# A four-layer graph network: the adjacency also given turned, its fp32r tiles loaded from DRAM

### What does this kernel compute?

```python
s = (x @ Wq.T + bq) * D**-0.5 @ (x @ Wk.T).T + (1 - adj) * -10000.0
x = layernorm(x + softmax(s) @ (x @ Wv.T + bv))
x = layernorm(x + leaky(((adj / adj.sum(-1, keepdims=True)) @ x) @ W.T + b, 0.01))
# layer 2: four heads of 32 columns, e = leaky(s_i + s_j, 0.2), softmax over i where adj > 0
x = layernorm(x + einsum('bijh,bihd->bjhd', alpha, Wh))
# layer 3: A1 = adj + I, d = rsqrt(A1.sum(-1))
x = layernorm(x + (A1 * d[:, :, None] * d[:, None, :]) @ x @ B)
```

### Which lines change?

The host also gives `adj_turned`, the adjacency with its last two axes exchanged, in fp32. Each graph's 4 MB of it are first copied by one DMA from DRAM to DRAM (`copy_turned`, issued by ScalarE's queue), and SyncE's queue loads them as eight 512 KB tiles into one new buffer `wide`, once for layer 1 and once for layer 3; a tile is loaded again when its products of the use before are done. The DMA transposes and `widen` are gone; GpSimd adds the diagonal of layer 3 tile by tile in fp32. The fp16 adjacency has one buffer, loaded after the last use of the graph before; the masks are loaded separately into `maskb` once the scores of the graph before are done, and ScalarE turns them into masks in place, all eight in a row. The head matrices have three buffers. The weights of v come with those of q and k.

```diff
+    adj_turned_flat = adj_turned.rearrange("b m n -> b (m n)").rearrange("b (a c) -> b a c", a=P)
     out_v = out.rearrange("b (t p) d -> b p t d", p=P)
     sj_dram = nc.dram_tensor("sj_rows", (H, N), F32).ap()
+    turned_dram = nc.dram_tensor("adj_turned_copies", (NB, N, N), F32).ap()
+    turned_flat = turned_dram.rearrange("b m n -> b (m n)").rearrange("b (a c) -> b a c", a=P)
+    turned_v = turned_dram.rearrange("b (t p) n -> b p t n", p=P)
...
-        adjs = [sb(f"adj{p}", [P, T, N], F16) for p in range(2)]
-        adjT = sb("adjT", [P, T, N], F16)
-        wide_low = sb("wide_low", [P, T // 2, N], F32R)
+        adj16 = sb("adj16", [P, T, N], F16)
+        wide = sb("wide", [P, T, N], F32R)
...
-        cmat = sb("cmat", [P, 2, T, N], F16)
-        OLDER_T = {"full": cmat[:, 1, :, :], "last": adjs[NB % 2][:, :, :]}
...
-        C_OF = [cmat[:, 1, :, :], cmat[:, 0, :, :], maskb[:, :, :], cmat[:, 0, :, :]]
-        C_LAST = [cmat[:, 0, :, :], cmat[:, 1, :, :], adjT[:, :, :], maskb[:, :, :]]
+        cmat = sb("cmat", [P, 3, T, N], F16)
+        C_OF = [cmat[:, 0, :, :], cmat[:, 1, :, :], cmat[:, 2, :, :], cmat[:, 0, :, :]]
+        C_LAST = [cmat[:, 0, :, :], cmat[:, 1, :, :], cmat[:, 2, :, :], maskb[:, :, :]]
...
+        def nth_load(agg, g):
+            return max(0, 2 * g.base - 1) if agg == "agg1" else min(2 * g.base + 2, 2 * NB - 1)
+        def last_use(n):
+            if n == 0:
+                return "agg1", Graph(0)
+            if n == 2 * NB - 1:
+                return "agg3", Graph(NB - 1)
+            return ("agg1", Graph((n + 1) // 2)) if n % 2 else ("agg3", Graph((n - 2) // 2))
...
-            load(qkb_s[:, :], qkb, qk_in)
+            load(first_weights[:, :], wq_wk_wv_bq, qk_in)
             for t in range(T):
                 if t == T // 2:
-                    load(late_weights[:, :], wv_w1_b3, wv_in)
+                    load(late_weights[:, :], w1_b3, late_in)
                     load(x0[:, :, :], x_v[0], x_in)
...
-            def turn_adj(g):
...
+            def load_wide(agg, g):
+                n = nth_load(agg, g)
+                sp.wait_ge(copied, g.count(16, 16))
                 for t in range(T):
-                    if g.base == 0:
-                        sp.wait_ge(rowsums, t + 1)
-                    elif t % 4 == 0:
-                        sp.wait_ge(adj_in[g.parity][t // 4], adjs_loaded(g))
-                    sp.dma_start_transpose(adjT[:, :, t * P:(t + 1) * P], adjs[g.parity][:, t, :]).then_inc(turned, 16)
-            def turn_older(kind, o):
-                if kind == "last":
-                    sp.wait_ge(c_made, o.count(H * T))
-                    sp.wait_ge(full["mask"], o.count(2))
-                    sp.wait_ge(turned_older, o.count(16 * 6))
-                    sp.wait_ge(turned_last, o.count(16 * 2))
-                else:
-                    sp.wait_ge(full["c"], o.count(2 * H, 2))
-                for t in range(T):
-                    sp.dma_start_transpose(OLDER_T[kind][:, :, t * P:(t + 1) * P], adjs[o.parity][:, t, :])\
-                        .then_inc(turned_older if t < 6 else turned_last, 16)
+                    if n > 0 and t < T - 1:
+                        sp.wait_ge(wide_used, (T - 1) * (n - 1) + t + 1)
+                    elif n > 0:
+                        used, of = last_use(n - 1)
+                        sp.wait_ge(full[used], of.count(2, 2))
+                    sp.dma_start(wide[:, t, :].bitcast(F32), turned_v[number(g)][:, t, :]).then_inc(wide_in[t], 16)
             def step(kind, g):
                 o = g.before()
-                if kind != "last":
-                    turn_adj(g)
-                if kind == "last":
-                    turn_older(kind, o)
-                if kind != "first":
+                following = Graph(g.base + 1)
+                if kind == "first":
+                    load_wide("agg1", g)
+                else:
                     spread_sj(o)
                     for h in ROWS[kind]:
-                        if kind == "full" and h == 2 and (g.base > 1):
-                            store(o.before())
                         fetch_sj(kind, o, h)
-                if kind == "last":
+                if o.base >= 1:
                     store(o.before())
-                if kind != "last" and (g.base < NB - 1):
+                if kind != "last" and following.base < NB:
                     sp.wait_ge(full["st"], g.count(T, T))
-                    sp.dma_start(xT[:, :], xTl[number(Graph(g.base + 1))]).then_inc(xT_in, 16)
+                    sp.dma_start(xT[:, :], xTl[number(following)]).then_inc(xT_in, 16)
                     sp.wait_ge(y_made[0], g.count(2, 2))
-                    sp.dma_start(x0[:, :, :], x_v[number(Graph(g.base + 1))]).then_inc(x_in, 16)
+                    sp.dma_start(x0[:, :, :], x_v[number(following)]).then_inc(x_in, 16)
                 if kind == "full":
-                    turn_older(kind, o)
+                    load_wide("agg3", o)
+                if kind != "last" and following.base < NB:
+                    load_wide("agg1", following)
+                elif kind == "full":
+                    load_wide("agg3", g)
...
+            def load_masks(g):
+                pool.wait_ge(full["st"], g.before().count(T, T))
+                load_adj(g, maskb, mask_in)
...
-            pool.wait_ge(guarded, T // 2)
-            load_adj(Graph(1))
...
-            def add_diagonal(kind, g):
...
+            def add_diagonal(g, tiles):
+                for t in tiles:
+                    pool.wait_ge(wide_in[t], 16 * (nth_load("agg3", g) + 1))
+                    diagonal = wide[:, t, t * P:(t + 1) * P]
+                    pool.tensor_tensor(diagonal, diagonal.bitcast(F32), identf[:, :], ALU.add).then_inc(diag_added, 1)
             def step(kind, g):
                 o = g.before()
+                following = Graph(g.base + 1)
                 if kind != "last":
                     bias_x0(g)
-                if kind == "last":
-                    pool.wait_ge(normed[1], o.count(2, 2))
-                    add_diagonal(kind, o)
                 if kind != "first":
                     split_values(kind, o)
                     if kind == "last":
                         rstd_of(3, o.before())
                 if kind != "last":
-                    rstd_of(0, g)
+                    rstd_of(0, g, [0])
+                    if following.base < NB:
+                        load_masks(following)
+                    rstd_of(0, g, [1])
                     degree_of(g)
-                if kind != "first":
-                    if kind == "full":
-                        add_diagonal(kind, o)
+                if kind == "last":
+                    add_diagonal(o, range(T))
                     rstd_of(2, o)
-                    if o.base < NB - 2:
-                        pool.wait_ge(full["mask"], o.count(2, 2))
-                        pool.wait_ge(c_made, o.count(H * T, H * T))
-                        load_adj(Graph(o.base + 2))
+                if kind == "full":
+                    rstd_of(2, o, [0])
+                    add_diagonal(o, range(0, 2))
+                    rstd_of(2, o, [1])
+                    add_diagonal(o, range(2, T))
+                    pool.wait_ge(full["mask"], o.count(2, 2))
+                    pool.wait_ge(c_made, o.count(H * T, H * T))
+                    load_adj(g, adj16, adj_in)
...
+            def copy_turned(g):
+                if g.base > 0:
+                    act.wait_ge(copied, g.count(16))
+                act.dma_start(turned_flat[g.base], adj_turned_flat[g.base]).then_inc(copied, 16)
             def make_maskb(g, tiles):
                 for t in tiles:
-                    if t % 4 == 0:
-                        act.wait_ge(full["st"], g.before().count(T, t + 4))
-                    if t == 0 and (g.base > 1):
-                        act.wait_ge(full["c"], g.before().count(2 * H, -2))
+                    if t == 0:
+                        act.wait_ge(guarded, g.before().count(T, T))
                         act.wait_ge(degrees, g.before().count(4))
                     if t % 4 == 0:
-                        act.wait_ge(adj_in[g.parity][t // 4], adjs_loaded(g))
-                    act.activation(maskb[:, t, :], adjs[g.parity][:, t, :], ACT.Copy, bias=-NEG, scale=NEG,
+                        act.wait_ge(mask_in[t // 4], g.count(16))
+                    act.activation(maskb[:, t, :], maskb[:, t, :], ACT.Copy, bias=-NEG, scale=NEG,
                                    accum_out=rowacc[g.parity][:, t:t + 1]).then_inc(maskb_made, 1)
             def take_sums(name, g, dst, halves=range(2)):
                 for c in halves:
                     act.wait_ge(full[name], g.count(2, c + 1))
                     act.activation(dst[:, c * 512:(c + 1) * 512], Z[:, c, :], ACT.Copy).then_inc(read[name], 1)
-            def widen(kind, g, agg, tiles):
...
+                    copy_turned(g)
                 else:
```

(135 more changed lines are left out.)

1 line of the change is left out of this document (removed).

### What does the profiler show before the change?

The page is one execution under the profiler, slowest core; times in us unless marked ns, Lnnn a source line. Parts: engine busy times, 40 slices in busy tenths (PEclk is TensorE's granted clock), DMA queues, the critical chain, the costliest instruction groups (busy, mean ns, idle before and its releaser), DMA issues.

```text
span 852.7 us, 25431 instructions
## 1 busy us (share of the span) xinstructions
PE 809.3 (95%) x10877; PEld 671.9 (79%) x10877; DVE 707.8 (83%) x1639; ACT 619.2 (73%) x736; POOL 295.4 (35%) x309
## 2 busy tenths in 40 slices
PE   7988999999999999999999999999999999996895
PEld 3764799867997689867998679976899679983894
DVE  5439887999889987989979898799879989796985
ACT  3755784987769785787768878597757977676862
POOL 0222541336223432326313362144423253135502
PEclk9999999999999999999999999999999999999898
DMA  7953127570459326491474704884154912760110
GB/s 277 180 118 68 57 76 102 105 145 23 113 93 155 95 77 108 68 174 50 125 103 83 167 1 126 102 140 109 51 126 58 192 52 75 89 114 26 51 29 25
DMA packets 167136, 83.69 MB, mean 98 GB/s; under 512 B 136656, under 2 KB 153808, under 8 KB 167024
## 3 DMA queue, kind: packets, MB, share of 16 engines
q1 hardware_dynamic: 159488, 66.87, 38.9%
q0 software_dynamic: 7392, 14.68, 9.8%
q10 hardware_dynamic: 144, 0.52, 0.2%
HBM read 58.85 MB, written 4.33 MB: 74 GB/s over the span
## 4 chain that ended last, share of the span: by engine, by line
PE 79%; DVE 12%; issue 4%; ACT 3%; DMA 1%; POOL 1%; SPq 0%; POOLq 0%; DVEq 0%; ACTq 0%
PE ring L1333 19%; PE Z L1297 13%; PE ring L1263 13%; PE ring L1310 11%; PE Z L1350 11%; PE ring L1257 3%; DVE ring L815 2%; PE ring L1366 2%; PE ring L1198 2%; PE ring L1182 1%; ACT steps L682 1%; DVE cmat L868 1%; DVE x L993 1%; DVE meanvar L889 1%; DMA late_weights<-in_wv_w_b_dram 1%
## 5 line engine op out<-in xcount | busy, mean ns | idle before, releaser
L682 ACT ACTIVATE steps<-sjrow,steepsi 128x1024 bf16<-128x1024 f32 x256 | 275.0, 1138 | 90.4 <-DVE cmat L868 70.2
L868 DVE TENSOR_TENSOR cmat<-steps,adj 128x1024 f16<-128x1024 bf16 x184 | 156.7, 897 | 34.4 <-PE ring L1333 21.4
L1297 PEld LDWEIGHTS Z<-vv,probs 128*128 128x128 f32 x1024 | 123.1, 192 | 21.4 <-issue 17.2
L1333 PE MATMUL ring<-vparts,cmat 128*128 128x66 bf16 x4224 | 135.1, 193 | 0.4 <-issue 0.2
L1333 PEld LDWEIGHTS ring<-vparts,cmat 128*128 128x128 f16 x4224 | 133.3, 97 | 1.0 <-issue 0.8
L1263 PE MATMUL ring<-qT,xT 128*128 128x512 f32 x256 | 124.3, 608 | 0.6 <-DVE smax L815 0.6
L1297 PE MATMUL Z<-vv,probs 128*128 128x129 f32 x1024 | 123.4, 275 | 0.0
L698 ACT ACTIVATE probs<-ring 128x1024 f32<-128x1024 f32 x64 | 65.4, 1023 | 52.5 <-PE ring L1263 45.1
L504 POOL TENSOR_SCALAR vareps<-meanvar 128x4 f32<-128x4 f32 x64 | 14.8, 231 | 248.6 <-DVE meanvar L889 248.6
L1310 PE MATMUL ring<-vparts,adj 128*128 128x132 bf16 x1536 | 94.0, 222 | 0.0
L1310 PEld LDWEIGHTS ring<-vparts,adj 128*128 128x128 f16 x1536 | 93.3, 96 | 0.1
(11 more groups left out here) (133 smaller groups left out, 1308.0 us busy)
## 6 DMA issues: line engine op xcount, KB each, us to landing
sjrow<-sj_rows SPq DMA_DIRECT2D x31, 512.0 KB, 4.2
adj<-in_adj_dram POOLq DMA_DIRECT2D x14, 1024.0 KB, 11.1
cmat<-in_adj_dram SPq DMA_DIRECT2D x8, 512.0 KB, 7.6
x<-in_x_dram SPq DMA_DIRECT2D x8, 512.0 KB, 4.2
out_dram<-x SPq DMA_DIRECT2D x16, 256.0 KB, 2.4
xT<-in_xT_dram SPq DMA_DIRECT2D x7, 512.0 KB, 5.0
adjT<-adj SPq DMA_TRANSPOSE x64, 3.4
cmat<-adj SPq DMA_TRANSPOSE x56, 4.5
```

The source lines that it names most:

```text
L682: act.activation(steps[:, n % STEPS, :], sjrow[:, h % 2, :], ACT.Relu, bias=steepsi[:, t, h:h + 1], scale=STEEP).then_inc(step_made, 1)
L868: dve.tensor_tensor(c_of[:, t, :], steps[:, n % STEPS, :], adjs[o.parity][:, t, :], ALU.min)\
L1297: last = pe.matmul(zq[:, q, 0:D + 1], probs[:, n % 2, j, q * P:(q + 1) * P], vv[:, kt, :], start=kt == 0 and q % 2 == 0, stop=kt == T - 1, ...
L1333: last = pe.matmul(s[:, jt, 0:VW], c_of[:, t, jt * P:(jt + 1) * P], vparts[:, t, h, part, :], start=t == 0 and part == 0, stop=t == T - 1 ...
```

### How fast was the old version?

| | before |
|---|---|
| median of 3 executions | 854.78 us (854.6 to 855.1) |
| the profiled execution's own time | 854.5 us |
| span of its trace | 852.7 us |
| mean granted clock of PE | 0.991 |
| PE busy | 809.3 us (95%) |
| DVE busy | 707.8 us (83%) |
| ACT busy | 619.2 us (73%) |
| POOL busy | 295.4 us (35%) |
| moved by DMA | 83.69 MB, mean 98 GB/s |
| x loaded, 512 KB, issue to landing | 4.2 us median |
| xT loaded, 512 KB, issue to landing | 5.0 us median |
| ACT widening (`widen`), all 128 tiles | 125.9 us busy, 1.04 to 1.05 us each |
| first aggregation, first product | 53.65 us |

### Did it help?

Slower: a run takes 4.0% more time than it did.

The change makes the kernel slower: 889.32 us median (883.89 to 892.44, 6 runs) against 854.94 us (854.6 to 855.94, 6 runs), a ratio of 1.0395 with a 95% interval of 1.0371 to 1.0419. That is 34.4 us. The profiled execution of the new kernel is its fastest one, 883.9 us with a span of 882.1 us, so the two traces differ by 29.4 us. The runs are also more uneven than before, 8.6 us from end to end against 1.3 us.

What follows compares the result with a forecast made beforehand. The prediction took TensorE to bound the kernel, busy for 809.3 of 852.7 us. Its terms summed as 854.8 - 3.5 + 4 + 1 = 856 us, no change that matters, with a range of 849 to 868 us.

Steps and rivals of the forecast that it cites:

- TensorE bounds the kernel, and ScalarE's 126 us of widening are worth almost nothing.: Whole kernel: TensorE, busy 809.3 of 852.7 us, sets the time; removing 126 us of ScalarE widening gains almost nothing directly.
- With no mask tile ahead of x2T, each middle graph gains 0.5 us.: Middle graphs: ScalarE takes x2T without a mask tile before it, gaining 0.5 us in each of six, 3 us.
- One weight wait at the start goes, 0.5 us.: Start of the kernel: one wait for weights disappears, gaining about 0.5 us.
- The masks of graph 1 come late, and with them x2T, by 4 us.: First graph: four more mask tiles at 1.24 us end at about 78, so x2T comes 4 us later and TensorE waits.
- Tile 4 is free at 457 us and needed at 463, and a 512 KB load takes 4 to 5 us, so the tiles of layer 3 just fit.: Turn from layer 1 to layer 3: wide tiles reload as layer 1 frees them, just in time.
- About 1 us in all for contention by copies and loads.: DMA traffic: contention by copies and loads costs about 1 us in all.
- The path to slower that was named: Copy through DRAM and tile reload come late: 5 us before first aggregation, 1 us in each of seven later graphs, 868 us.

### Why was the prediction wrong?

The forecast was 856 us, no change that matters, in a range of 849 to 868; the kernel took 889.3 us. The main cause is the second load of the turned tiles (the transposed adjacency, eight tiles of 128 rows): the one fp32r buffer serves layer 1 and then, at once, layer 3 of another graph, and 4 MB must come in between at the rate of the DMA engines. With that load and its diagonal left out, the double aggregations were back at 17.2 us each and the kernel took 870.5 us, 18.8 us less. The second cause is that the separate mask loads starve PE of instructions: with them left out it took 876.9 us, 12.4 us less; with both left out 857.6 us, 2.3 us above the kernel before.

- *TensorE bounds the kernel, and ScalarE's 126 us of widening are worth almost nothing.* Right. ScalarE's busy time fell from 619.2 to 498.3 us, and all that is seen to come back of it is x2T (the input of the heads, which ScalarE takes from PE's results) taken sooner.
- *With no mask tile ahead of x2T, each middle graph gains 0.5 us.* Right in kind, a little high. With both loads left out the stretch between two double aggregations is 82.4 us in six steps, against 82.5 to 83.2 us before, 2 us in all where 3 us were forecast, and PE's wait for x2T fell from 1.07 to 0.68 us in a step.
- *One weight wait at the start goes, 0.5 us.* The wait of 1.06 us is gone, and the first exact scores start at 16.80 us against 17.23. But their four products took 3.68 us against 1.98, since the granted clock from 16 to 21 us was 0.66 in the new trace and 1.00 in the old. It was 1.00 in four traces of experiments with the same start and 0.66 and 0.72 in the other two, so this is uneven and not a steady cost. The first aggregation began 1.5 us later than before, and the clock is not the reason: in the traces at 1.00 it began at 55.1 to 56.6 us, in those at 0.66 and 0.72 at 55.0 to 55.5 us. The reason stays open.
- *The masks of graph 1 come late, and with them x2T, by 4 us.* Right in kind, and right in size partly by luck. x2T was taken at 78.42 us against 74.19, but 1.5 us of that is the later first aggregation. The four more mask tiles had been put at 1.24 us each, the activation and the accumulator read added; in both traces the tiles start 1.04 us apart, so four are 4.2 us, part of which ScalarE had been idle. The stretch from the first aggregation to the next became 3.7 us longer. With the old order put back, on top of the two loads left out, it went from 90.3 to 86.8 us.
- *Tile 4 is free at 457 us and needed at 463, and a 512 KB load takes 4 to 5 us, so the tiles of layer 3 just fit.* This is the step that failed. The 4.2 and 5.0 us were those of x and xT, loaded with little beside them, and tile 4 was not the one to ask about. The row at 457.81 us is in fact layer 1's last use of tile 7, the last of the eight; tile 4 is free at about 456.3 us. Its load took 4.8 to 6.0 us and was in time. That of the last tile was not: it is free at 458.5 us and needed at about 464.4, and it took 6.4 to 8.1 us and GpSimd's add, because its load stands behind the others. Once the DMA engines were full the tiles landed 1.28 us apart, while PE lets go of one in 0.9 us in layer 1 and asks for the last four 0.5 us apart in layer 3. Each double aggregation (layer 1 of one graph and layer 3 of the one before, back to back) became 1.6 to 3.0 us longer, 14.5 us in seven. It is the bytes: with half of them in the same number of loads the seven took 120.8 us in place of 135.4, with GpSimd's adds gone still 132.6 us.
- *About 1 us in all for contention by copies and loads.* The term was mis-sized, and its mechanism not seen. The profile lists two instruction queues among the DMA queues. In the six full steps with mask loads PE stopped in the sums of the heads for 0.7 to 1.8 us at a time, with no wait that the profile shows and an instruction packet begun late: in one of these gaps PE had started 4,772 matmuls and weight loads when the packet began, against 4,554 to 4,582 in the kernel before and in the three experiments without the mask loads. Without the mask loads the gaps were gone, and with another 4 MB adjacency load moved into step 7 a gap of 1.51 us appeared there. The profile of before could have warned: it shows the instruction queues, and PE, at 95% busy, has little slack. The Trainium skill, "DMA: Bandwidth & Descriptors", section "Queues, rings and completion order", says that each DMA engine goes round robin between its queues and changes only at packet boundaries; a fetch that starts late behind 4 MB of casting loads is compatible with it, but that this is how it comes about is not shown, since the trace does not have the requests themselves.
- *Not named at all:* one fp16 adjacency buffer in place of two. In the last step, which has no scores to cover the load, VectorE waited 6.92 us for it and the stretch grew from 68.0 to 71.2 us. It shrank to 68.3 us when the second load of the tiles was gone and the adjacency was asked for sooner.

The path to slower that was named was of the right kind, late reloads in each graph, but priced at 1 us a graph where 2.1 us was measured; and its first part, a late first aggregation, did not come (its first product began at 55.13 us against 53.65, and PE had not waited for the tiles).

Open: the traces are of single executions, and that of the changed kernel is 5 us faster than its median. What makes its runs uneven (883.9 to 892.4 us) was not tried, nor what makes the first aggregation begin 1.5 us later. The copies through DRAM could not be taken out by themselves, so their own price is known only as small, some 1 us: with both loads left out and the old order of the masks, copies still there, the kernel takes 856.3 us against 855.3.

### What carries over to other kernels?

Before a chip-side transform is swapped for a load, compare rates and not latencies: bytes between release and use, divided by what such a row of loads gives from its first release to its last landing, against the time in which the consumer eats them. The rate of full DMA engines flatters: here they moved 358 to 380 GB/s when full, by which 4.19 MB are 11 to 12 us, an estimate; but the eight tiles took 13.6 to 15.3 us, and in the kernel before only about 13 us pass between PE's last use of the first tile in layer 1 and its first use of the eighth in layer 3. A buffer that serves two uses back to back needs its second contents to be elsewhere already, in a second buffer or in a smaller type; the fp16 copy, widened by an engine with slack, was just that. And when PE runs thousands of small instructions without a pause, large loads must not fall there: their price is a gap that the profile puts down to "issue".

### What did the runs show of the hardware?

- Instruction packets start late beside data loads. At the gap of 1.79 us two of them started 6.3 us apart, against 4.2 us before and 3.6 us without the mask loads; at the gap that the moved adjacency load made, 7.2 us against 3.8 to 4.1 us ahead of it. The copies from DRAM to DRAM (4 MB read, 4 MB written, 13.4 to 14.6 us each) ran while PE made the scores and the sums of the masks, and no such gap stands there; but PE went through its instructions more slowly then (in step 2 the packets around the copy are 21 us apart, in the sums of the heads about 4), so this does not show that copies are harmless.
- The loads of SyncE's and GpSimd's queues share one capacity: the first half of the adjacency, a casting load that lands 1 MB, took 13.5 to 15.2 us behind and beside the loads of the tiles, and 8.2 to 9.3 us where it was asked for ahead of them, with layer 3's loads left out. The Trainium skill, "DMA: Bandwidth & Descriptors", section "Issuing engines are not separate DMA queues", states that they all run on the same 16 DMA engines and interleave; the trace agrees.
- One start of the new kernel had the granted clock at 0.50, the lower of its two levels (1.2 GHz), from 16.9 to 20.3 us, and other starts of the same code stayed at 1.00 (2.4 GHz) there: four products of the first exact scores took 3.68 us against 1.98. In both cases PE had waited 0.58 to 0.68 us at a time for VectorE just before.
- A row of 512 KB loads lands 1.28 us apart once under way (about 410 GB/s), but the second came 2.2 to 3.1 us after the first in the seven double aggregations, although it was asked for 0.9 us after it.
